# One transcendental on ScalarE for three short VectorE chains at the end of a transformer kernel

## The edit

The integer guess of 1/sqrt(v) and three Newton steps on VectorE become: r = 1/v on VectorE, sqrt(r) on ScalarE, one Newton step on VectorE. Two semaphores carry r to ScalarE and the root back. It is done in `scales_at_once` only, that is for the three layer norms of `end()`. ScalarE gets small activations of one element with Sqrt or Exp (`ready_for`) at four places, and takes three square roots. There is none ahead of `affinity`, whose function is Tanh, nor between it and `root(2)`.

```diff
+    ready = sb("ready", [P, 1])
+    s_recip = sem("s_recip")
+    s_root = sem("s_root")
@@ ScalarE
+        def root(n):
+            act.wait_ge(s_recip, n + 1)
+            act.activation(rstd2[:, :], ntmp2[:, :], ACT.Sqrt).then_inc(s_root, 1)
+        def ready_for(function):
+            act.activation(ready[0:1, 0:1], ones[0:1, 0:1], function)
         def end():
+            ready_for(ACT.Sqrt)
+            root(0)
             later_normalise(LAST, 0, xres, xn1_ready, (2, 3))
             for j in range(2):
                 turned(LAST, "xt1", j, xt1_full, x2t[0], xt1_hi_ready)
             for t in range(NT):
                 mixture_rows(LAST, t)
+            ready_for(ACT.Exp)
             for t in range(NT):
                 expert_high(NEXT, t)
             gate_exp(LAST)
             gated_high(LAST)
+            ready_for(ACT.Sqrt)
+            root(1)
             later_normalise(LAST, 1, tokens(LAST), xn2_ready, (2, 3))
             for j in range(B_NT):
                 affinity(LAST, j)
+            root(2)
             later_normalise(LAST, 2, tokens(LAST), xn3_ready, (2, 3))
             for j in range(2):
                 turned(LAST, "xt3", j, xt3_full, x2t[0], xt3_hi_ready)
+            ready_for(ACT.Exp)
             turned_gates(LAST)
@@ VectorE
         def scales_at_once(s, n, src):
             later_stats(src)
-            later_variances()
-            later_scales(s, n)
+            chain.wait()
+            moments(dve, chain, moment2, var_eps2[:, :], stats2)
+            dve.reciprocal(ntmp2[:, :], var_eps2[:, :]).then_inc(s_recip, 1)
+            dve.wait_ge(s_root, n + 1)
+            rsqrt_newton(dve, chain, rstd2[:, :], ntmp2[:, :], var_eps2[:, :], 1)
+            dve.scalar_tensor_tensor(out=shift2[:, :], in0=moment2[:, :, 0], scalar=-1.0, in1=rstd2[:, :],
+                                     op0=ALU.mult, op1=ALU.mult).then_inc(scales[n].sem, 1)
             normalise_half(n, src)
```

## What the kernel has to compute

```python
def _layernorm(x, axis=-1, eps=1e-05):
    m = jnp.mean(x, axis=axis, keepdims=True)
    v = jnp.var(x, axis=axis, keepdims=True)
    return (x - m) / jnp.sqrt(v + eps)

x = x + tanh(g_xattn[0]) * L0_xattn(_layernorm(x), ctx, ...)   # 16 heads of 128
x = x + tanh(g_ffn[0])   * L0_ffn(_layernorm(x), ...)          # top 2 of 8 experts, softmax of the two
x = x + tanh(g_xattn[1]) * L1_xattn(_layernorm(x), ctx, ctx)   # sigmoid of the affinities
x = x + tanh(g_ffn[1])   * L1_ffn(_layernorm(x), ...)          # top 1 of 8 experts
```

## Baseline

| what | value |
|---|---|
| median of 3 runs | 1337.51 us (1336.44 to 1338.62) |
| the profiled execution: its own time | 1337.48 us |
| the profiled execution: its span | 1334.5 us |
| TensorE (PE) busy | 1315.5 us, 99% of the span |
| VectorE (DVE) busy | 764.8 us, 57% |
| ScalarE (ACT) busy | 737.5 us, 55% |
| chain that ended last | PE 93%, DVE 4%, ACT 1%, issue 1% |
| granted TensorE clock | 9 (90% or more of full speed) in all 40 slices |

### Profiler output for the unedited kernel

The page is one execution under the profiler, slowest core; times in us unless marked ns, Lnnn a source line. Parts: engine busy times, 40 slices in busy tenths (PEclk is TensorE's granted clock), DMA queues, the critical chain, the costliest instruction groups (busy, mean ns, idle before and its releaser), DMA issues.

```text
span 1334.5 us, 26642 instructions
## 1 busy us (share of the span) xinstructions
PE 1315.5 (99%) x10389; PEld 1160.0 (87%) x10389; DVE 764.8 (57%) x2317; ACT 737.5 (55%) x2092; POOL 67.7 (5%) x112
## 2 busy tenths in 40 slices
PE   8999999999999999999999999999999999999988
PEld 8889889988998789988899888998899888998877
DVE  6744556646565555655566465564656654564585
ACT  4366656556465564655555664555655556466522
POOL 0000000000000000010000100001000000001010
PEclk9999999999999999999999999999999999999999
DMA  8321531132123221224112141213212212122100
GB/s 298 122 80 64 143 127 64 64 97 96 48 64 96 80 96 48 70 75 127 64 39 89 64 127 49 68 60 112 96 48 64 80 52 98 59 64 79 49 1 32
DMA packets 51452, 108.47 MB, mean 81 GB/s; under 512 B 8225, under 2 KB 32001, under 8 KB 50689
## 3 DMA queue, kind: packets, MB, share of 16 engines
q1 hardware_dynamic: 51328, 106.77, 24.7%
HBM read 89.98 MB, written 16.78 MB: 80 GB/s over the span
## 4 chain that ended last, share of the span: by engine, by line
PE 93%; DVE 4%; ACT 1%; issue 1%; DMA 0%; SPq 0%; DVEq 0%; ACTq 0%
PE bank L114 64%; PE bank L1053 8%; PE bank L1063 5%; PE bank L1022 3%; PE bank L1163 3%; PE bank L1175 2%; PE bank L1042 2%; PE bank L991 2%; PE bank L1012 1%; PE bank L1117 1%; PE bank L1205 1%; ACT logit L755 1%; PE bank L1029 0%; DMA raw<-in_L_xattn_q_w_dram 0%; PE bank L983 0%
## 5 line engine op out<-in xcount | busy, mean ns | idle before, releaser
L755 ACT ACTIVATE logit<-logit,least 128x64 f32<-128x64 f32 x512 | 171.0, 337 | 180.5 <-DVE least L1562 180.5
L114 PE MATMUL bank<-sv,ct_hi 128*128 128x256 f32 x1024 | 195.8, 290 | 0.0
L114 PE MATMUL bank<-so,ao_hi 128*128 128x256 f32 x1008 | 194.0, 291 | 0.1
L114 PEld LDWEIGHTS bank<-sv,ct_hi 128*128 128x128 f32 x1024 | 158.2, 188 | 13.0 <-issue 10.7
L114 PEld LDWEIGHTS bank<-so,ao_hi 128*128 128x128 f32 x1008 | 153.3, 188 | 7.7 <-issue 7.6
L1053 PEld LDWEIGHTS bank<-pt,v_sb 128*128 128x128 f32 x1024 | 133.2, 191 | 17.3 <-issue 6.8
L773 ACT ACTIVATE v_sb<-bank 128x512 f32<-128x512 f32 x128 | 76.3, 596 | 127.2 <-PE bank L114 127.2
L114 PE MATMUL bank<-sv,ct_lo 128*128 128x256 f32 x512 | 142.9, 279 | 0.0
L114 PE MATMUL bank<-so,ao_lo 128*128 128x256 f32 x504 | 140.5, 279 | 0.0
L1053 PE MATMUL bank<-pt,v_sb 128*128 128x128 f32 x1024 | 135.2, 275 | 4.4 <-issue 4.3
L1550 DVE SCALAR_TENSOR_TENSOR ao_lo<-bank,vecs,ao_hi 128x512 fp32r<-128x512 f32 x126 | 94.6, 751 | 77.3 <-ACT ao_hi L749 77.1
(11 more groups left out here) (239 smaller groups left out, 2592.7 us busy)
## 6 DMA issues: line engine op xcount, KB each, us to landing
sv<-v_scratch SPq DMA_DIRECT2D x56, 512.0 KB, 3.4
so<-o_scratch SPq DMA_DIRECT2D x56, 512.0 KB, 3.3
xin<-in_x_dram SPq DMA_DIRECT2D x8, 512.0 KB, 4.8
cin<-in_ctx_dram SPq DMA_DIRECT2D x32, 128.0 KB, 4.8
xres<-in_x_dram SPq DMA_DIRECT2D x8, 512.0 KB, 4.7
c_scratch<-cs SPq DMA_DIRECT2D x8, 512.0 KB, 4.9
v_scratch<-sv SPq DMA_DIRECT2D x8, 512.0 KB, 2.8
o_scratch<-so SPq DMA_DIRECT2D x8, 512.0 KB, 2.6
```

Source lines behind the costliest of these rows:

```text
L114: last = pe.matmul(out, lhs[a], rhs[b], start=start and n == 0, stop=stop and n == 2, **kw)
L755: last = act.activation(logit[:, h % 2, t, :], logit[:, h % 2, t, :], ACT.Exp, scale=-1.0, bias=least[:, h % 2, t:t + 1], accum_out=rsum[: ...
```

## Expected

TensorE was taken to bound the main loop, and dependences between engines the tail. The terms -2.2 + 0.65 + 0.9 = -0.65 us gave 1336.9 us, with a range of 1335.3 to 1338.5.

## On the chip

Change in run time: -0.26%.

| | before | after |
|---|---|---|
| median | 1337.51 us (17 runs, 1336.31 to 1339.65) | 1333.91 us (17 runs, 1333.62 to 1335.23) |
| ratio after / before | | 0.9974, 95% interval 0.9967 to 0.9981 |
| profiled execution: its time, its span | 1337.48, 1334.5 us | 1333.91, 1332.1 us |
| start of the tail (first residual of the last group) | 1270.58 us | 1269.96 us |
| the tail, to the end of the last residual | 1331.93 - 1270.58 = 61.35 us | 1329.62 - 1269.96 = 59.66 us |

The account below looks back on a forecast made before the run.

Parts of the forecast that it names:

- Main loop: Ahead of the tail: TensorE bounds it and the change leaves it alone, so only some 60 us of 1337 can move.
- The chains: From first replaced operation to shift vector: 2.19 us becomes some 1.05, 1.1 us less a norm, 2.2 in norms 1 and 2.
- Norm 3: Third norm of the tail: not on the path, as TensorE works through 48 matmuls of the other group until 1311.97 us.
- Its table switch: At root(2): the switch takes back norm 3's gain, 1.1 against 1.28 us, and stays under the 48 matmuls.
- The switch at the gate: Ahead of the expert copies: it pushes the gate's exponential back by about 0.65 us.
- The switch at the first Tanh: Behind the first Tanh's wait: it delays eight activations that end about 0.4 us ahead of their use, costing some 0.9 us.
- this case: At the first Tanh: were the switch done ahead of its wait, the gain would be about 1.5 us.
- The sum: Whole change: -2.2 for the norms, +0.65 and +0.9 for two switches, -0.65 us or 0.05%.

## Review

### Why the time fell by 3.6 us and not by 0.6

The main cause is the tail, which got 1.69 us shorter: norms 1 and 2 lie in its chain of waits and each takes 1.15 us less, while the table switches give back only 0.6 us. A second part, 0.8 to 0.9 us, comes from the place of a new tile in SBUF. The last 1.0 us of the difference of the medians is open. The tail alone would have given 1337.51 - 1.69 = 1335.8 us, within the 1335.3 to 1338.5 that were forecast; with the second part it is 1335.0, outside.

**Main loop.** The prediction took the main loop as left alone by the change. That step failed. The change puts a tile of four bytes a partition near the front of SBUF, ahead of nearly all others, which move on by it (the traces list no addresses). From 224 us to the start of the tail the kernel took 1046.9 us before and 1046.1 after. The kernel before with the tile and semaphores alone took 1045.9; with the semaphores alone 1046.8; the changed kernel with the tile behind all others took 1046.9, and the faster of its executions took 1334.8 to 1334.9 us where those of the changed kernel took 1333.6 to 1333.9. So 0.8 to 0.9 us of the gain have nothing to do with layer norms. They go with 1000 matmuls of the output projection, 192.5 us against 191.7. Which property of the addresses does it wasn't tried.

**The chains.** Eleven dependent operations of 0.2 us were to become a reciprocal, a root with its handovers, and three operations: 1.1 us less a norm, in norms 1 and 2. This was right. From the first replaced operation to the shift vector it is 2.19 us before and 1.04 after, 1.15 us less. Each handover between VectorE and ScalarE takes 0.02 us here. In norm 2 the gain has met its end: before, TensorE waited 0.94 us for the shift vector among its filler matmuls, and now the 21 fillers run without a break, so a still shorter norm 2 would need fewer of them (not tried).

**Norm 3.** It was said to be hidden under 48 matmuls of the other group. This was right: with norm 3 alone put back the tail took 59.64 us against 59.66. Its table switch was priced as cancelling its gain behind a wait; that was wrong, as the switch was over at 1302.98 us and the root came at 1306.87, but it did not matter.

**The switch at the gate** stands ahead of the expert copies and holds up the gate's exponential behind them. It was priced at 0.65 us and cost 0.43: without any switches the exponential came 14.77 us after the tail's start, with them 15.20. The price had left out that ScalarE idled for 0.17 us ahead of the copies, which the switch now fills, and that the exponential starts 0.09 us before the copies end.

**The switch at the first Tanh** was priced at 0.9 us, because it was expected to start only behind the wait for the affinities, as the one switch on record (the kernel's first, at 7.51 us) had begun only when an awaited transfer had landed. This step failed. In the trace the switch stands directly ahead of its activation and did not wait for what the activation waits for. It ran from 1296.36 to 1297.64, where ScalarE had idled for 1.04 us before, and cost 0.2 us. The prediction had named this case, with a gain of about 1.5 us, but did not choose it. Why the first switch did wait is argued and not tested: two waits are written ahead of its activation, and one of them seems to have gone to the switch.

With the switch forced behind the wait by one more small activation the tail grew by 1.21 us. Against no switch at all that is some 1.4 us, 0.2 of it for the small activation. So behind the wait, too, the price of 0.9 was too low. It took the full 0.4 us between the last Tanh and its use as slack, but 0.14 us of that is the handover to TensorE, and each half of the products that has to wait then takes 1.95 us instead of 1.80, half of the 3.60.

The Trainium skill, "ScalarE: Activation LUTs", section "What ACT_TABLE_LOAD costs", gives some 1283 ns for the load and 1380 ns of drain, about 2.66 us a switch. The trace agrees with the first number at 1.28 us; of the second it shows nothing, as the load starts 0.02 us after the activation ahead of it and the next activation 0.02 us after the load.

**The sum** for the tail was -2.2 + 0.65 + 0.9 = -0.65 us. Measured it is -2 x 1.15 + 0.43 + 0.2 = -1.67, against 61.35 - 59.66 = 1.69 us. Put back alone, norm 1 with its switches costs 0.73 us and norm 2 with its own 0.96, which make the same 1.69.

**What is left.** 1.69 and 0.85 make 2.5 us of 3.6. Among 24 executions of the kernel before, the nine with a mean granted clock of 1.0 have a median of 1336.49 us, and 1336.49 - 1333.91 = 2.6 us, just these two parts; the fastest executions, 1336.31 and 1333.62, differ by 2.7. The other fifteen show a clock of 0.997 to 0.999, and most of them are longer; of the 17 of the kernel after none does. So the last 1.0 us of the difference of the medians goes together with executions at a lower clock. Why the kernel before has more of them isn't settled. With old addresses and an old tail it was 50 of 77 (6 of the 11 with the semaphores alone among them), with new addresses and an old tail 3 of 11, with old addresses and the new tail 0 of 11, and with a single norm put back 0 and 1 of 11. That points to the tail as a whole, but it is a count, not a cause shown, and it does not tell whether the addresses have a part. The one profile that holds such an execution, of the kernel with the semaphores alone, has the lower clock where it costs nothing, at and behind the last matmuls (TensorE by stretches: us, PE busy and count, granted clock, DMA share, GB/s):

```profile
1320.00:1330.00 10.00, 9.63 (x70) 1.00 0.07 25
1330.00:1336.00 6.00, 1.07 (x10) 0.75 0.14 46
```

That execution's span was 1334.4 us, among the shortest of its kernel. Where the clock falls in the longer ones is not recorded.

### What to carry to other kernels

- Before pricing a table switch, see on which instruction the wait sits: where the activation alone waits, the switch runs in ScalarE's idle time ahead of it (0.2 us here), and forced behind the wait it cost 1.2 us more.
- A new tile in front of others moves the tiles of the whole kernel (0.8 to 0.9 us here). Where the gain hoped for is under 0.2%, put it last or time the tile alone, before a result is given to the change.
- In a tail that is a chain of tiny dependent operations, count them: each cost 0.2 us where it was in the chain, and nothing where TensorE had 5.9 us of other work.

### What the runs showed of the hardware that was not expected

- A tile of four bytes a partition ahead of the others changed matmuls of 128x256 by 0.8 ns each (192.5 to 191.7 us for 1000), while those of the value projection stayed within 0.2 us (191.4 and 191.2 us).
- Six table switches of 1.28 us each, 7.7 us in all, and the four one-element activations that place some of them cost 0.6 us of the tail.
- A one-element activation takes 0.2 us, as much as one on 128x4 numbers, and the activation behind it starts 0.1 us before its end (1283.14 + 0.20 against 1283.25).
